# Sums of squares of two pairs folded into one row of TensorE's sums, with four sequences per loop round in a 30 x 16 matching kernel

**Trace summary.** How to read it: one execution, slowest core, us unless ns; L and a number is a source line. 1 busy time by engine, 2 the same in 40 slices (tenths; PEclk the granted TensorE clock), 3 DMA queues, 4 the chain that set the end, 5 groups by cost and what they waited for, 6 DMA issues and landing times.

```text
span 2729.9 us, 60409 instructions
## 1 busy us (share of the span) xinstructions
PE 2680.4 (98%) x16002; PEld 2208.8 (81%) x16002; DVE 2125.8 (78%) x5415; ACT 2115.8 (78%) x4906; POOL 1873.6 (69%) x1236
## 2 busy tenths in 40 slices
PE   7999999999999999999999999999999999999996
PEld 5888888888888888888888888888888888888885
DVE  6877777778777787777877877787777877777775
ACT  6777877777777787777877777777777777777775
POOL 4776767767666676766767667676766766667675
PEclk9999999999999999999999999999999999999998
DMA  8667666666766766676676666666667666676764
GB/s 286 189 182 193 188 191 192 187 197 192 191 193 182 203 188 190 177 195 196 190 192 184 186 185 183 192 190 192 191 177 208 193 190 191 177 209 186 194 175 129
DMA packets 246172, 520.47 MB, mean 191 GB/s; under 512 B 40872, under 2 KB 175888, under 8 KB 245753
## 3 DMA queue, kind: packets, MB, share of 16 engines
q1 hardware_dynamic: 244889, 512.83, 67.4%
q10 hardware_dynamic: 864, 2.97, 0.3%
HBM read 512.18 MB, written 3.52 MB: 189 GB/s over the span
## 4 chain that ended last, share of the span: by engine, by line
PE 97%; issue 1%; DMA 1%; DVE 0%; POOL 0%; ACT 0%; SPq 0%; POOLq 0%; DVEq 0%; ACTq 0%
PE banks L810 93%; PE banks L781 4%; DMA raw_all<-L_conv_train_feats 0%; DMA te_rkb<-rkd 0%; DMA rkd<-rk_rows 0%; PE banks L825 0%; SPq L233 0%; POOL tsc_all L510 0%; DVE lo_all L646 0%; POOL prods L527 0%; POOL terms L541 0%; DVE banks L719 0%; DVE banks L635 0%; DVE banks L721 0%; PE banks L791 0%
## 5 line engine op out<-in xcount | busy, mean ns | idle before, releaser
L670 DVE CUSTOM_DVE_ANT_0 banks<-banks,labb 121x484 f32<-121x484 f32 x1920 | 1270.8, 668 | 553.2 <-ACT banks L400 546.3
L400 ACT ACTIVATE banks<-banks 121x484 f32<-121x484 f32 x1920 | 1078.5, 562 | 571.0 <-PE banks L810 555.0
L810 PE MATMUL banks<-hi_all,te_hi 128*121 128x484 f32 x3840 | 1164.4, 384 | 6.1 <-ACT hi_all L447 5.3
L810 PE MATMUL banks<-lo_all,te_hi 128*121 128x484 f32 x3840 | 1156.2, 382 | 4.2 <-issue 4.2
L810 PE MATMUL banks<-hi_all,te_lo 128*121 128x484 f32 x3840 | 1156.4, 382 | 0.0
L504 POOL TENSOR_TENSOR sumsq<-sq_all 128x484 f32<-128x484 f32 x484 | 597.3, 1234 | 805.5 <-DVE lo_all L646 805.1
L510 POOL TENSOR_TENSOR tsc_all<-raw_all,rkb 128x968 f32<-128x968 f32 x483 | 1102.9, 2283 | 27.4 <-DMA rkb<-rkd 27.4
L810 PEld LDWEIGHTS banks<-hi_all,te_hi 128*121 128x121 f32 x3840 | 694.4, 183 | 158.1 <-issue 19.1
L810 PEld LDWEIGHTS banks<-lo_all,te_hi 128*121 128x121 f32 x3840 | 701.2, 183 | 148.5 <-issue 5.6
L810 PEld LDWEIGHTS banks<-hi_all,te_lo 128*121 128x121 f32 x3840 | 701.1, 183 | 142.4
L646 DVE TENSOR_TENSOR lo_all<-tsc_all,hi_all 128x968 fp32r<-128x968 f32 x481 | 623.3, 1296 | 0.0
(11 more groups left out here) (68 smaller groups left out, 457.2 us busy)
## 6 DMA issues: line engine op xcount, KB each, us to landing
raw_all<-L_conv_train_feats SPq DMA_DIRECT2D x494, 484.0 KB, 7.3
rkb<-rkd SPq DMA_DIRECT2D x485, 242.0 KB, 6.8
labb<-labd SPq DMA_DIRECT2D x482, 228.8 KB
te_both<-L_conv_test_feat SPq DMA_DIRECT2D x17, 484.0 KB, 8.9
te_both<-L_conv_train_labels SPq DMA_DIRECT2D x32, 226.9 KB, 3.7
rkd<-rk_rows SPq DMA_DIRECT2D x260, 2.8 KB
te_rkb<-rkd SPq DMA_DIRECT2D x17, 242.0 KB, 5.7
one<-quotd SPq DMA_DIRECT2D x68, 58.6 KB
```

Of the source, the lines that this page charges most:

```text
L400: act.activation(bank, bank, ACT.Exp, accum_out=column(den, par, s, t)).then_inc(exped, 1)
L670: dve.tensor_tensor_reduce(out=s_bank[(s * JT + t) % BANKS], in0=s_bank[(s * JT + t) % BANKS], in1=labb[s % LAB][:, :], scale=1.0, scalar=0.0,
L810: mm = pe.matmul(s_bank[(s * JT + t) % BANKS], te_part(te, par, c, t), part[:, c, :], start=(k == 0), stop=(k == 5))
```

**Timings so far.**

| | before |
|---|---|
| median of 3 runs (lowest to highest) | 2731.92 us (2730.7 to 2733.91) |
| the profiled execution | 2732.06 us, its span 2729.9 us |
| TensorE matmul busy | 2680.4 us, 98% of the span |
| VectorE busy | 2125.8 us, 78% |
| ScalarE busy | 2115.8 us, 78% |
| GpSimd busy | 1873.6 us, 69% |
| DMA queue q1, share of 16 engines | 67.4%, 512.83 MB |
| TensorE on the chain that ended last | 97% of the span |
| mean granted TensorE clock | 0.996 of full speed |

**Task.**

```python
tr = tr / jnp.sqrt(jnp.einsum('bij,bij->bj', tr, tr))[:, None, :]
te = te / jnp.sqrt(jnp.einsum('bij,bij->bj', te, te))[:, None, :]
sim = jnp.einsum('bij,bik->bjk', te, tr)              # 16 x 484 x (30*484)
p = jax.nn.softmax(softmax_temp * sim, axis=3)        # over the 484 train pixels
pmt_down = jnp.einsum('mnij,mnj->mni', p, labels_down)
pmt = _bilinear(pmt_down, (88, 88))
mean, std = pmt.mean(0), pmt.std(0, ddof=1)
out = jnp.exp(20.0 / (1.0 + std ** 2) - 20.0) * mean + x
```

**Modification.** The sum of squares of an even pair goes to `own`, that of the odd pair behind it to `mate`. Three SBUF to SBUF moves of 64 partitions exchange halves: the upper half of `own` and the upper half of `mate` go to the two halves of `halves`, and the lower half of `mate` goes to the upper half of `own`. ScalarE copies `halves` to PSUM (`air`), VectorE adds that to `own` (`fold`). One tile of 128 partitions then holds 64 partial sums of each of two pairs, and `norm` takes three tiles in place of six, with a weight that has two columns of ones. The three copies and three adds of a body stand in the slots of its first three pairs; the third add stands behind the weighing of the third block of the third pair, and `norm` waits for it. Loads are issued 22 pairs ahead in place of 20, squares are taken 18 ahead in place of 16, and a loop round holds four sequences in place of two.

```diff
@@ -21,12 +21,15 @@
 U = 6
 BODIES = NMEM // U
 PAIRS = NMEM * NSEQ
-TWO = 2 * NMEM
+ROUND_OF = 4
+TWO = ROUND_OF * NMEM
 SLOT = NMEM + 1
 NCOL = NSEQ * SLOT
 RAW = 20
-SUM = 10
+OWN = 5
+MATE = 2
+HALF = 3
 RK = 4
 LAB = 4
 TSC = 3
@@ -34,7 +37,8 @@
 LO = 3
 BANKS = 6
-SQUARE = 16
+SQUARE = 18
+LOAD = 22
 SCALE = 4
 ROUND = 3
 REST = 2
...
@@ -105,7 +112,11 @@
         raw = [raw_all[:, s] for s in range(RAW)]
         sq_all = sb("sq_all", [P, 2, CC, PIX])
         sq = [sq_all[:, s] for s in range(2)]
-        sumsq = sb("sumsq", [P, SUM, PIX])
+        own = sb("own", [P, OWN, PIX])
+        mate = sb("mate", [P, MATE, PIX])
+        halves = sb("halves", [P, HALF, PIX])
         rkb = [sb(f"rkb{s}", [P, PIX]) for s in range(RK)]
         tsc_all = sb("tsc_all", [P, TSC, CC, PIX])
         tsc = [tsc_all[:, s] for s in range(TSC)]
...
@@ -178,6 +188,7 @@
         te_first, first_pair, first_rk = psum[1][:, 0:2, 0:PIX], psum[0][:, 2:4, 0:PIX], psum[0][:, 0, 0:PIX]
         n_next = psum[0][:, 1, 0:JP]
+        fold_bank = n_bank[:, 0:PIX]
         n_sum, n_y, n_z = (n_bank[:, k * P:k * P + JP] for k in range(3))
         const_in, tables_in, lab_in, te_in, x_in = sem("const_in"), sem("tables_in"), sem("lab_in"), sem("te_in"), sem("x_in")
...
@@ -213,7 +226,11 @@
         def slots():
             for s in range(TWO):
-                yield s, s // NMEM, s % NMEM // U, s % U
+                yield s, s // NMEM % 2, s % NMEM // U, s % U
+        def moves(x, n2=0):
+            return n2 * (TWO // 2 // HALF * 16) + (x // HALF - FOLD0 // HALF + 1) * 16
         def either(eng, sequences):
...
@@ -247,6 +264,18 @@
                 sp.wait_ge(root, b * RSQ + RSQ)
                 for g in range(4):
                     sp.dma_start(rkd[par, 0:n_rows, g * JP:(g + 1) * JP], rk_rows[32 * g:32 * g + n_rows, :]).then_inc(rk_out, 16)
+            def move(q, p, n2=0):
+                x = p // 2
+                if p % 2 == 0:
+                    sp.wait_ge(added, q + 1)
+                    sp.dma_start(halves[0:P // 2, x % HALF, :], own[P // 2:P, x % OWN, :]).then_inc(own_out[x % HALF], 16)
+                else:
+                    sp.wait_ge(added, q + 1)
+                    sp.dma_start(halves[P // 2:P, x % HALF, :], mate[P // 2:P, x % MATE, :]).then_inc(mate_out[x % HALF], 16)
+                    sp.wait_ge(own_out[x % HALF], moves(x, n2))
+                    sp.dma_start(own[P // 2:P, x % OWN, :], mate[0:P // 2, x % MATE, :]).then_inc(mate_in[x % HALF], 16)
             def spread(s, b):
                 sp.dma_start(rkb[s % RK][:, :], rkd[b % 2, s % U:s % U + 1, :].broadcast_to((P, PIX))).then_inc(rkb_in[s % RK], 16)
@@ -311,12 +340,17 @@
             sp.dma_start(ways[:, :, :].rearrange("p k x -> p (k x)"), c_along.broadcast_to((WL, 5 * GX * UPS))).then_inc(tables_in, 16)
             sp.wait_ge(first_scaled, 1)
             keep_roots(1, 1, U)
-            with sp.Fori(0, NSEQ // 2) as n2:
+            sp.wait_ge(mulled, LOAD - RAW)
+            for q in range(RAW, LOAD):
+                load(q, q, 0)
+            for q in range(FIRST, SQUARE - 1):
+                move(q, q)
+            with sp.Fori(0, NSEQ // ROUND_OF) as n2:
                 for s, par, i, u in slots():
-                    q, n = n2 * TWO + s, n2 * 2 + par
+                    q, n = n2 * TWO + s, n2 * ROUND_OF + s // NMEM
                     b = s // U + 1
-                    sp.wait_ge(mulled, q + (SPREAD - RK + 1))
+                    sp.wait_ge(mulled, q + max(SPREAD - RK + 1, LOAD - RAW + 1))
                     if u == U - SPREAD:
                         sp.wait_ge(rk_out, (n2 * (TWO // U) + b) * 64 + 64)
                         if i == 2:
@@ -326,7 +360,11 @@
                         sp.wait_ge(labd_out, n * 32 + 64)
                     sp.wait_ge(summed, q * JT + (SUMMED0 + JT * (LABELS - LAB + 1)))
                     spread_labels(s + LABELS, (s + LABELS) // NMEM % 2)
-                    load(s + RAW, (s + RAW) % NMEM, (n2 * 2 + (s + RAW) // NMEM) % NSEQ)
+                    if s % 2:
+                        sp.wait_ge(aired, n2 * (TWO // 2) + ((s + SQUARE - 1) // 2 - HALF - FOLD0 + 1))
+                    load(s + LOAD, (s + LOAD) % NMEM, (n2 * ROUND_OF + (s + LOAD) // NMEM) % NSEQ)
+                    move(q + (SQUARE - 1), s + (SQUARE - 1), n2)
                     if u == U - 1:
                         sp.wait_ge(mulled, q + 1)
...
@@ -413,6 +457,16 @@
             def round_test(n, par):
                 act.wait_ge(te_scaled, n * CC + CC)
                 act.copy(te_hi[:, par * (CC * PIX):(par + 1) * (CC * PIX)], te_sc.rearrange("p c k -> p (c k)")).then_inc(te_rounded, 1)
+            def air(b, x, n2):
+                act.wait_ge(own_out[x % HALF], moves(x, n2))
+                act.wait_ge(mate_out[x % HALF], moves(x, n2))
+                if x % FOLDS == 0:
+                    act.wait_ge(root, b * RSQ)
+                else:
+                    act.wait_ge(folded, n2 * (TWO // 2) + (x - FOLD0))
+                act.copy(fold_bank, halves[:, x % HALF, :]).then_inc(aired, 1)
             def even(n):
                 act.wait_ge(lined, n + 2)
@@ -452,14 +506,16 @@
                 square(q, q, 1)
             def sequences(guarded):
-                with act.Fori(0, NSEQ // 2) as n2:
+                with act.Fori(0, NSEQ // ROUND_OF) as n2:
                     for s, par, i, u in slots():
-                        q, n = n2 * TWO + s, n2 * 2 + par
+                        q, n = n2 * TWO + s, n2 * ROUND_OF + s // NMEM
                         if i == 0 and u == 0:
                             act.wait_ge(divided, n * FIN + DIVIDED0)
                         exps(q, s, par, 0, guarded)
                         square(q + SQUARE, s + SQUARE, n2 * (TWO // RAW) + ((s + SQUARE) // RAW + 1))
                         exps(q, s, par, 1, guarded)
+                        if u < FOLDS:
+                            air(n2 * (TWO // U) + (s // U + 2), (s // U + 2) * FOLDS + u, n2)
                         exps(q, s, par, 2, guarded)
                         round_up(q + ROUND, s + ROUND)
                         exps(q, s, par, 3, guarded)
@@ -481,27 +537,37 @@
...
+            pool.wait_ge(inited, 10)
+            pool.memset(hots2[0:P // 2, 30:31], 1.0).then_inc(inited, 1)
+            pool.wait_ge(inited, 11)
+            pool.memset(hots2[P // 2:P, 31:32], 1.0).then_inc(inited, 1)
+            def add(q, s, n2=0):
                 pool.wait_ge(squared, q + 1)
-                if s >= SUM:
-                    pool.wait_ge(normed, bodies + ((s - SUM) // U + 1))
-                pool.tensor_tensor(sumsq[:, s % SUM, :], sq[s % 2][:, 0, :], sq[s % 2][:, 1, :], ALU.add).then_inc(added, 1)
+                x = s // 2
+                if s % 2 == 0:
+                    if x >= FOLD0 + OWN:
+                        pool.wait_ge(normed, n2 * (TWO // U) + ((x - OWN) // FOLDS + 1))
+                    to = own[:, x % OWN, :]
+                else:
+                    if x >= FOLD0 + MATE:
+                        pool.wait_ge(mate_out[(x - MATE) % HALF], moves(x - MATE, n2))
+                        pool.wait_ge(mate_in[(x - MATE) % HALF], moves(x - MATE, n2))
+                    to = mate[:, x % MATE, :]
+                pool.tensor_tensor(to, sq[s % 2][:, 0, :], sq[s % 2][:, 1, :], ALU.add).then_inc(added, 1)
             def scale(q, s, loads):
                 pool.wait_ge(rkb_in[s % RK], loads * 16)
...
@@ -578,12 +644,12 @@
                 add(q, q)
             scale(3, 3, 1)
-            with pool.Fori(0, NSEQ // 2) as n2:
+            with pool.Fori(0, NSEQ // ROUND_OF) as n2:
                 for s, par, i, u in slots():
-                    q, n = n2 * TWO + s, n2 * 2 + par
+                    q, n = n2 * TWO + s, n2 * ROUND_OF + s // NMEM
                     pool.wait_ge(rest, q + (REST + 1))
-                    add(q + SQUARE, s + SQUARE, n2 * (TWO // U))
+                    add(q + SQUARE, s + SQUARE, n2)
                     scale(q + SCALE, s + SCALE, n2 * (TWO // RK) + ((s + SCALE) // RK + 1))
                     if i == 1 and u == 0:
                         add_test(n + 1)
@@ -644,6 +710,11 @@
             def take_rest(q, s):
                 dve.wait_ge(rounded, q + 1)
                 dve.tensor_tensor(lo[s % LO], tsc[s % TSC], hi[s % HI].bitcast(F32), ALU.subtract).then_inc(rest, 1)
+            def fold(x, n2):
+                dve.wait_ge(aired, n2 * (TWO // 2) + (x - FOLD0 + 1))
+                dve.wait_ge(mate_in[x % HALF], moves(x, n2))
+                dve.tensor_tensor(own[:, x % OWN, :], fold_bank, own[:, x % OWN, :], ALU.add).then_inc(folded, 1)
             def scale_test(n, c):
...
@@ -744,6 +815,8 @@
                             weigh(q, s, par, t)
                             if t == 0:
                                 take_rest(q + REST, s + REST)
+                            if t == 2 and u < FOLDS:
+                                fold((s // U + 2) * FOLDS + u, n2)
```

(68 more changed lines are left out.)

**Predicted.** TensorE, busy 98% of the span, was taken to bound the loop. From 2732 us, a net 26 us for the loop, 4 for the start and 2 for moves gave 2764 us; predicted 2762 us, range 2736 to 2788 us.

**Outcome.** The edit cost 3.4% of the run time.

| | before | after |
|---|---|---|
| median (lowest to highest), 6 runs each | 2732.91 us (2730.7 to 2735.93) | 2826.1 us (2821.49 to 2831.62) |
| ratio, 95% interval | | 1.0339 [1.0324, 1.0353] |
| the profiled execution, its span | 2732.06, 2729.9 us | 2826.9, 2825.1 us |
| TensorE busy | 2680.4 us | 2662.2 us |
| VectorE, ScalarE busy | 2125.8, 2115.8 us | 2227.5, 2227.5 us |

The change costs 93 us, three times what was forecast, and the time lies above the range. TensorE works less and still ends later. The page after: the chain that ended last by engine and by line.

The account below looks back on a forecast made before the run.

Parts of the forecast that it names:

- waits for the fold in the loop: At `norm` in each of 80 bodies, TensorE waits about 1.05 us for VectorE's third fold: 84 us slower.
- shorter `norm`: On TensorE's chain, three rows of 0.23 us fewer per `norm` save 0.69 us in each of 80 bodies: 55 us.
- loop edges: At the loop's inner edges, four of seven go with four sequences per round, at 0.80 us each: about 3 us saved.
- start, up to the first `norm`: At the start, GpSimd's add for pair 17 waits for moves, which holds TensorE once for some 4 us.
- moves in the loop: In the loop, moves issued two pairs before their use should mostly be hidden; 2 us allowed.
- forecast of the DMA load: In the loop, DMA work grows from 67% to about 80%, with the moves mostly hidden.
- The way to the other side: At `norm`, VectorE's shifted order has the fold done when TensorE comes; only the saving stays, about 2685 us; faster 0.12.

**Why the prediction had the direction right and the size wrong.**

The prediction said 30 us slower, to 2762 us with a range up to 2788; measured were 93 us slower, 2826 us. Its main mechanism, that TensorE waits at `norm` for the third fold, holds and is the main cause. What failed is what its sum has beside this wait: the clock behind the waits is missing, the start is far too small, the loop edges have the wrong sign, and the saving is too large. Term by term, in us of the profiled spans, which differ by 95.2:

| term | forecast | measured |
|---|---|---|
| waits for the fold in the loop | +84 | +91.7 |
| shorter `norm` | -55 | -43.5 |
| lower clock behind the first body's wait | none | +20.7 |
| loop edges | -3 | +9.7 |
| start, up to the first `norm` | +4 | +18.1 |
| moves in the loop | +2 | none seen in the bodies |
| behind the last `norm` | none | -0.9 |

The forecast terms add up to 2764 us, 2 more than the time forecast.

**The main cause: TensorE waits for the third fold at `norm`, and behind the longest of these waits its clock falls.** The prediction put a wait of 1.05 us in each of 80 bodies, since VectorE adds the third tile only after the third weighing of the same pair. Measured: TensorE waited for the fold 80 times, 95.8 us in all, 4.1 us of it at the start. With `norm` issued one block of scores later, and nothing else changed, that wait was 13.6 us and the kernel took 2726.1 us in place of 2826.1. Where TensorE meets the fold decides over 100 us: 82 us of waits and some 19 us of clock, as the fall behind the very first `norm` stayed. The costs of the start and of the edges stayed; the shorter `norm` pays for them.

**One wait for all bodies was too coarse.** The prediction read one body, the second of a sequence, whose wait came out at 0.8 us. In the first body VectorE also does the quotients of the last sequence one pair earlier (a reciprocal of 0.90 us and four small operations, about 2.2 us), and with a fold in each of the first three pairs it has no slack to win that back: 1.97 us. The fourth body waits 1.33 us. This cause is read from the order of VectorE's work in the trace; no run tested it.

**The clock was left out.** Behind the first body's wait (4.1 us once, 1.95 to 1.98 us in the other 15 sequences) the granted clock was 0.50 for 3 to 4 us in 13 of 16 sequences, 1.6 us each, 21 us in all. The kernel before had no such waits inside its loop and stood at 1.00 there. The control is in the same run: three sequences with the same wait and no fall took 33.39 us for the step in place of 34.9 to 35.0. What parts the three from the thirteen stays open. The clock fell in the same way at two of the three loop edges and at the start. The Trainium skill, on the page "TensorE: Matmul & The Clock Gate", section "HAM oscillation — how this bites in real kernels", describes a kernel whose TensorE falls to the lower clock at every wait for a transfer, waits longer than those of the bodies here, and pays for it each time anew. This trace agrees in that each fall is paid anew, 13 times; it differs in that waits of 1.97 us were enough, and that three of them had no fall.

**The saving was 44 us, not 55.** The prediction scaled the time of `norm` by its number of matmuls. A plain `norm` went from 1.38 to 0.83 us on the chain, 0.55 us less where 0.69 was forecast: half the matmuls took 60% of the time, so a part of it does not go with their number.

**The loop edge went the other way.** Forecast were 3 us gained from four edges fewer, and that is what the longer round alone gave on the kernel before (2.4 us, its interval touching none). But in the kernel after an edge costs 5.7 us in place of 1.05, so three edges cost 17 us where seven had cost 7. About 3 of these 17 us are falls of the clock behind TensorE's idle time there. Both round lengths pay it (5.5 us per edge with two sequences per round, and 23 us more time), and moves of one partition in place of 64 bring it to 3.1 us. So the size of the moves is shown to make 2.6 us of the 4.6 us that an edge became dearer; what makes the other 2 us, and by what way the moves act, is not shown. The Trainium skill, on the page "Runtime: NRT & Kernel Launch", section "Instruction fetch mechanics", states that a taken branch to code outside the fetched window needs a DMA fetch of the target first; that fits a wait for which the trace names no releaser. The trace agrees in part: 17 instruction packets fell in the step with the edge and 4 in the step ahead of it. But it was 15 in the kernel before with four sequences per round, whose edge costs 1.1 us, so no row here ties the longer wait to the moves. The longer round is the good part of the change here: it saves four of these edges.

**The start cost 18 us, not 4.** The prediction saw that GpSimd must wait for moves at the start, and it does, for 10.3 us. It missed that ScalarE's first copy (4.8 us) and TensorE's first wait for the fold (4.1 us) hang on the same moves. SyncE issues from 42.9 to 55.5 us nothing but moves, since each move back waits until an earlier one has landed, the first one 8.4 us later; the next spread of inverse lengths, which a later pair needs, is issued behind them at 55.55 us, where before it was issued at 40.66. TensorE's waits from 30 to 72 us show what came of that (before, only the middle one occurred, with 5.3 us):

```profile
PE banks L882 <- DVE num L741: 9.0, 4, 4.4
PE banks L882 <- ACT hi_all L501: 6.2, 1, 6.2
PE banks L853 <- DVE own L717: 4.1, 1, 4.1
```

Its scores waited 9.0 us for VectorE, which none did before, and the granted clock was 0.50 from 50.1 to 63.7 us, where it stood at 1.00 before; by the steps from matmul to matmul this cost about 3 us, an estimate. With the 4.1 us for the fold, and the first scores 0.8 us later, that is about 17 of the 18 us. With a third buffer for the odd pairs' sums GpSimd's wait for the moves vanished and the first `norm` came only 3.2 us sooner; with the moves ahead of two loads, 1.4 us sooner; with moves of one partition, 1.2 us sooner. Starts differed by up to 2.8 us between traces where nothing was changed ahead of the moves, so these gains are hardly clear of that. No single one explains the 18 us, and how the waits of GpSimd, ScalarE and SyncE share it stays open.

**The forecast of the DMA load was low and did not matter in the bodies.** 80% was expected, 89.2% measured. With moves cut to one partition the share was 66.5%, the bodies' steps stayed within 0.05 us, and the kernel still took 2819.4 us. The traffic shows at the edges, and at the start by some 2 us at most.

**The way to the other side** was said to be that the fold is done when TensorE comes, at 2685 us. Its own terms give 2680 us for that. With `norm` one block later this nearly holds in the loop, 38 us less than before over the 16 sequences, but start and edges took most of it back: 2726.1 us, 0.2% under before (ratio 0.9981, interval 0.9971 to 0.9990).

**What to carry to other kernels.**

When work is moved off the busiest engine, ask at which instruction that engine will meet the result, and lay the end of the new chain against it body by body, since other work of the helping engine shifts that end; here one block of scores between fold and `norm` was worth 100 us of 2826. Short waits on TensorE have a second price in the clock, which a mean hides: compare steps of equal bodies. Transfers that cost nothing in the steady loop can still be paid for where nothing runs ahead, at the start and at loop edges.

**What the runs showed of the hardware.**

- After waits of 1.95 to 1.98 us TensorE's granted clock was 0.50 for some 3 to 4 us in 12 of 15 cases, and so it was after the one wait of 4.1 us; after waits of 0.8 to 1.35 us it did not fall. At the loop edges of that kernel it fell after idle times of 4.66 and 4.14 us and not after 3.09 us; with two sequences per round it fell after 2.90 us at one edge and not after 2.91 us at another.
- A loop edge cost 1.05 us with the queue q1 at 67% and 5.2 to 6.8 us on average in the kernels with full-size moves, where q1 was at 88 to 92%; it was 5.5 us with two sequences per round and 5.7 us with four, of which about 1.1 us is the lower clock. The step with an edge drew 15 to 17 instruction packets with and without moves, other steps about 4.
- Moves of 121 KB from SBUF to SBUF, among loads of 484 KB, took a median of 8.1 us (`own` to `halves`), 8.2 us (`mate` to `halves`) and 5.9 us (`mate` to `own`) from issue to landing. The first at the start held the chain for 8.4 us; cut to one partition it still held it for 6.5 us, so most of that time does not go with the size of the move.
